# Band of the first attention: mask matmuls on TensorE, or a minimum on VectorE for the odd heads

## The edit

For the odd heads the two mask matmuls of a unit of scores are left out, and its first score matmul starts the accumulation. VectorE instead takes, in place, the smaller of each exponential and a limit, which is 3e38 inside the band and 0 outside. The limit is made once from the mask. Value products wait for these minima and come one unit of scores later. The copies and additions of output halves move by one to three units. The maxima keep their masks.

```diff
@@ ScalarE: the exponentials
                     nc.scalar.activation(prob[:, st, hd], bank(n % 2), ACT.Exp, scale=SCALE).then_inc(q["ex"], 1)
-                    if k % 2 and n % KT == 6:
+                    if k % 2 and n % KT == 7:
                         copy_half(k, 0)
-                    if k and k % 2 == 0 and n % KT == 2:
+                    if k and k % 2 == 0 and n % KT == 3:
                         copy_half(k - 1, 1)
@@ VectorE: the maxima
+                def band(n):
+                    k, st, hd = n // KT, n % KT // G, n % G
+                    if hd % 2:
+                        dve.wait_ge(w_bd, 1)
+                        dve.wait_ge(q["ex"], n + 1)
+                        cells = prob[:, st, hd].rearrange("p (t s) -> p t s", s=P)
+                        nc.vector.tensor_tensor(cells, cells, in_band[:].unsqueeze(1).broadcast_to([P, 4, P]),
+                                                ALU.min).then_inc(w_dm, 1)
+
+                dve.wait_ge(s_cst, 48)
+                nc.vector.tensor_scalar(in_band[:], b_("band_a")[:, 0:P], 0.0, 3e38, ALU.is_ge, ALU.mult).then_inc(w_bd, 1)
                 for m in range(MAX_UNITS * len(PASSES)):
...
                     n = m - MAX_AHEAD
-                    if n > 0 and n // KT % 2 == 1 and n % KT == 5:
+                    if n >= KT:
+                        band(n - 1)
+                    elif n in (1, 3, 5):
+                        band(n)
+                    if n > 0 and n // KT % 2 == 1 and n % KT == 7:
                         add_half(n // KT, 0)
-                    if n > KT and n // KT % 2 == 0 and n % KT == 1:
+                    if n > KT and n // KT % 2 == 0 and n % KT == 4:
                         add_half(n // KT - 1, 1)
                     if k == len(PASSES) - 1 and u == KT // 2:
                         first_numerators(AW)
+                last = KT * (len(PASSES) - 2)
+                band(last - 1)
                 step(len(PASSES) - 1)
+                band(last + 1)
+                band(last + 3)
                 add_half(len(PASSES) - 3, 1)
+                for n in range(last + 5, KT * len(PASSES), 2):
+                    band(n)
@@ TensorE: scores and value products
-                    masks(o)
+                    if hd % 2 == 0:
+                        masks(o)
...
-                                     ks[0:rows, hd, PAD + at:PAD + at + HB], qs[0:rows, hd, at:at + w], False, j == 3)
+                                     ks[0:rows, hd, PAD + at:PAD + at + HB], qs[0:rows, hd, at:at + w],
+                                     hd % 2 == 1, j == 3)
...
                 def values(k, st):
                     pe.wait_ge(q["ex"], KT * k + G * (st + 1))
+                    pe.wait_ge(w_dm, 2 * (2 * k + st + 1))
...
-                    if i == 1 and k:
+                    if i == 2 and k:
                         values(k - 1, 1)
-                    if i == 5:
+                    if i == 6:
                         values(k, 0)
```

More of the change, by code:

```diff
@@ L130, in build @@
         fm = sb("fm", [P, 128], F32)
+        in_band = sb("in_band", [P, P], F32)
         g_kv = sb("g_kv", [P, 3 * KVH * D], F32)
@@ L355, in build @@
         w_s = sem("max_scores")
+        w_bd = sem("band_limit_made")
+        w_dm = sem("odd_heads_banded_by_vector")
         w_oc = sem("win_out_copied")
```

## The program it belongs to

```python
def _sliding_window_attention(q, k, v, win):
    b, h, s, d = q.shape
    nb = s // win
    scale = 1.0 / jnp.sqrt(jnp.float32(d))
    ...
    scores = jnp.einsum('bhnqd,bhnkd->bhnqk', qb, k2) * scale
    qi = jnp.arange(win)[:, None]
    kj = jnp.arange(2 * win)[None, :]
    delta = qi - kj + win
    valid = (delta >= 0) & (delta <= win)
    ...
    slopes = jnp.exp2(-(jnp.arange(H, dtype=jnp.float32) + 1.0) * 8.0 / H)
    bias = slopes[:, None, None] * delta.astype(jnp.float32)
    scores = jnp.where(valid..., scores + bias[None, :, None], -jnp.inf)
    p = jax.nn.softmax(scores, axis=-1)
    out = jnp.einsum('bhnqk,bhnkd->bhnqd', p, v2)
    return out.reshape(b, h, s, d)
x = x + _L0_attn_a_ref(_layernorm(x, axis=-1), L0_attn_a_w_in, L0_attn_a_w_out)
```

## Where the time went without the edit

| what | before |
| --- | --- |
| time, median of 3 runs | 926.99 us (920.41 to 937.02) |
| profiled execution | 917.55 us, its span 915.7 us |
| TensorE busy | 860.1 us (94%) |
| ScalarE busy | 523.9 us (57%) |
| VectorE busy | 505.5 us (55%) |
| GpSimd busy | 174.5 us (19%) |
| first and last start of the 64 exponentials | 52.1 and 131.9 us |

### One profiled run, no edit

One profiled execution on the slowest core, in us unless ns is written; L12 is line 12 of the kernel. 1 busy time (PEld: TensorE's weight loads), 2 busy tenths in 40 slices (PEclk: granted clock), 3 DMA queues, 4 the chain that ended last, 5 costly groups with the idle time before them and its releaser, 6 DMA issues.

```text
span 915.7 us, 18543 instructions
## 1 busy us (share of the span) xinstructions
PE 860.1 (94%) x7792; PEld 404.8 (44%) x7807; DVE 505.5 (55%) x824; ACT 523.9 (57%) x754; POOL 174.5 (19%) x179
## 2 busy tenths in 40 slices
PE   7789989889999989989999999998999999999998
PEld 3567653423333335764443434443333333443443
DVE  3476635623334364884665535546888886143554
ACT  6134454689999955746665631247577665454121
POOL 3201012250001024320010320001335342014000
PEclk9999999989999999999999999999999999999999
DMA  7653224142121001000000066200212100005630
GB/s 191 233 146 114 71 86 186 61 128 89 47 82 58 1 24 59 4 4 1 0 0 1 1 152 147 75 0 8 110 68 93 73 22 1 0 1 117 151 116 36
DMA packets 25820, 63.16 MB, mean 69 GB/s; under 512 B 7132, under 2 KB 7580, under 8 KB 24316
## 3 DMA queue, kind: packets, MB, share of 16 engines
q1 hardware_dynamic: 24764, 59.76, 22.0%
q10 hardware_dynamic: 972, 2.20, 0.7%
HBM read 43.26 MB, written 5.87 MB: 54 GB/s over the span
## 4 chain that ended last, share of the span: by engine, by line
PE 63%; ACT 21%; DVE 6%; issue 6%; DMA 2%; POOL 2%; SPq 1%; ACTq 0%; DVEq 0%; POOLq 0%
PE ps L1779 62%; ACT work L1100 10%; ACT nrr L946 2%; ACT nrr L948 2%; ACT nsq L939 1%; DVE mxq L1396 1%; ACT work L1027 1%; POOL work L775 1%; ACT nrr L956 1%; ACT work L1129 1%; ACT nrr L953 1%; DMA stf<-aux 1%; DMA stf<-scr_k 0%; DMA x<-in_x 0%; PE ps L2233 0%
## 5 line engine op out<-in xcount | busy, mean ns | idle before, releaser
L1779 PE MATMUL ps<-work,vbuf 64*32 64x128 f32 (+6 forms) x2992 | 188.8, 401 | 3.0 <-ACT work L1027 1.2
L1779 PE MATMUL ps<-hz,wsb 128*128 128x512 f32 (+1 forms) x352 | 158.7, 600 | 7.0 <-ACT work L1201 4.4
L1100 ACT ACTIVATE work<-ps 128x1024 f32<-128x1024 f32 x144 | 132.3, 1498 | 2.9 <-PE ps L1779 2.9
L1779 PE MATMUL ps<-four 32*128 32x512 f32 (+3 forms) x768 | 107.3, 415 | 4.5 <-DMA four<-q_low 1.8
L1779 PEld LDWEIGHTS ps<-four 32*128 32x128 f32 x768 | 54.2, 184 | 110.8 <-issue 53.2
L1779 PEld LDWEIGHTS ps<-hz,wsb 128*128 128x128 f32 (+1 forms) x352 | 61.8, 187 | 83.6 <-issue 68.0
L1208 ACT ACTIVATE work<-ps 128x512 f32<-128x512 f32 x48 | 28.7, 597 | 117.2 <-PE ps L1779 117.2
L1162 ACT ACTIVATE work<-ps 128x1024 f32<-128x1024 f32 x72 | 73.6, 1024 | 36.5 <-PE ps L1779 36.4
L1779 PE MATMUL ps<-bsb 128*64 128x512 bf16 (+1 forms) x374 | 81.5, 386 | 10.6 <-DVE mxq L1396 3.6
L1466 DVE TENSOR_TENSOR work<-work,csb 128x1024 f32<-128x1024 f32 (+1 forms) x40 | 41.5, 1038 | 90.1 <-ACT work L1100 90.1
L1779 PE MATMUL ps<-work,wsb 128*128 128x512 f32 (+1 forms) x176 | 86.9, 603 | 1.0 <-DVE work L1693 1.0
(11 more groups left out here) (212 smaller groups left out, 1171.4 us busy)
## 6 DMA issues: line engine op xcount, KB each, us to landing
stf<-scr_w SPq DMA_DIRECT2D x32, 256.0 KB, 4.9
stf<-scr_w SPq DMA_DIRECT2D x64, 128.0 KB, 3.2
four<-scr_g SPq DMA_DIRECT2D x32, 128.0 KB, 2.7
four<-q_high SPq DMA_DIRECT2D x32, 128.0 KB, 2.3
four<-q_low SPq DMA_DIRECT2D x32, 128.0 KB, 2.0
stf<-scr_q SPq DMA_DIRECT2D x12, 192.0 KB
wsb<-in_w SPq DMA_DIRECT2D x1, 2192.0 KB, 12.6
rq<-in_rq SPq DMA_DIRECT2D x2, 1024.0 KB, 9.8
```

The source lines that it names most:

```text
L1100: nc.scalar.activation(probs_of(n)[:, 2 * k:2 * k + 2].rearrange("p h s -> p (h s)"), two(slot(2 * n + k)), ACT.Exp, scale=SCALE).then_inc ...
L1779: return nc.tensor.matmul(o, l, r, start=start, stop=stop, skip_group_check=True)
```

## Expected

TensorE set the pace; the minima were to move the limit to VectorE, coupled with TensorE. Five passes lose 10.5 us, the first breaks even, the last two gain 1: net 10 us slower, 937 us, range 923 to 948.

## Measured

Run time went up by 0.8%.

| what | before | after |
| --- | --- | --- |
| time, median of 20 runs | 924.29 us (916.24 to 937.02) | 928.76 us (924.85 to 942.11) |
| ratio to before | | 1.008 (95% interval 1.0057 to 1.0102), slower, by less than 2% |
| profiled execution | 917.55 us, its span 915.7 us | span 924.4 us |
| TensorE busy | 860.1 us | 858.9 us |
| VectorE busy | 505.5 us | 523.7 us |

The ratio is of about 7.4 us (0.008 x 924).

What follows compares the result with a forecast made beforehand.

Steps and rivals of the forecast that it cites:

- TensorE's own work stops setting the pace: Passes with maxima: 7.0 us of masks leave TensorE, 22 us of minima join VectorE, 10.3 us a pass against TensorE's 10.0.
- The price of a minimum: Each of 32 added 128x512 minima on VectorE takes 0.69 us, as a float32 addition does; 22 us in all.
- The coupling: Two banks hold maxima: TensorE waits about 1 us before each half for queued minima, then VectorE idles about 1 us.
- The size of a pass: A pass with maxima put at 13 us, an estimate; five passes x 2.1 = 10.5 us lost.
- The term that failed: VectorE's pass: 8 x 0.69 us of maxima, 1.4 maximum step, 0.65 addition, 4 x 0.69 minima, 10.3 us.
- The idle time: VectorE stands idle about 1 us while the value products of each half run on TensorE.
- One half's value products: On TensorE, the value products of one half of the output take about 1.5 us (102.71 to 104.23).
- The last two passes: Without maxima, TensorE saves 2 x 0.88 us and pays some 0.8 for the last minimum: 1 us gained.
- The first scored pass: The first pass of the stage about breaks even.
- the forecast's other side: VectorE's work fits between the products, its waits stay hidden, and 7 us of masks come off: 920 us.
- the forecast of 10 us: Net loss of the stage, 10 us, all of it showing because what follows waits for the stage's output.

## Review

### Why the prediction was right in direction, and where its steps missed

The main cause: each odd head's minimum, 0.68 us of VectorE, stood in VectorE's queue behind a maximum (and once a pass behind five more instructions), and TensorE's value products waited for it; while they ran, VectorE had no maximum to take, since only two banks hold them. The engines stood still in turn. In a pass of 11.86 us VectorE was busy for 9.15 us and TensorE for 9.38. With the same minima moved ahead of the maximum, five passes took 54.3 us, not 59.6, and 53.7 before the change. With the minima and their wait left out, and all else as changed, the stage took 78.1 us, against 88.1 with them and 81.7 before: they cost 10.0 us, the removed masks and the new order together gave 3.6, and 6.4 us of loss are left. The kernel before holds a pause of 1.8 us there that the changed one does not, and the changed one 0.84 us of a low clock; without both the loss is 7.4 us, an estimate. The measured loss of the whole kernel is 0.8% (0.57% to 1.02%), about 7.4 us.

1. That TensorE's own work stops setting the pace held. With the mask matmuls put back beside the minima, an undisturbed pass grew by 0.1 us for 0.88 us more work on TensorE. With each minimum cut to a quarter of its columns (0.28 us), the stage fell from 88.1 to 81.1 us. But VectorE's own work is not longer than TensorE's, as the forecast had it (10.3 us a pass against 10.0): it measured 9.15 us. The pace is set by the two waiting for each other.

2. The price of a minimum held: forecast 0.69 us from a float32 addition of the same size, measured 0.682 in the middle. The Trainium skill, page "VectorE: DVE Perf Modes", section on the TRN2 errata, gives (N + 151)/0.96 ns for a float32 addition of two tensors. Taken for a minimum, an estimate, that is 691 ns for 512 columns and 291 for 128, and the measured 682 and 283 agree within 3%.

3. The coupling was seen rightly: products waited for a minimum behind queued maxima (from about 90.9 to 91.6 us in the trace), and VectorE then idled 1.23 us while they ran. That this is most of the loss, the kernel with each minimum moved ahead of the maximum shows: 5.2 of 5.9 us came back in five passes. The ratio of that kernel to the kernel before, 1.0083 (1.0019 to 1.0146), does not show a gain, but it was taken at a low granted clock. Executions with a mean of 0.992 or more took 917.1 to 920.6 us with it, 925.5 to 926.6 with the change as it was, and 914.9 to 921.0 before.

4. The size of a pass missed. The forecast was 13 us, 2.1 us more than before; it took 11.9, 1.2 more (59.6 - 53.7 = 5.9 us for five, not 10.5). The term that failed is VectorE's work, 10.3 us. It added up the recorded lengths of the instructions, 0.69 us for each of twelve, but one behind another they start 0.60 us apart, which is 1.1 us less in a pass; measured, VectorE was busy for 9.15 us. The idle time was not overrated: forecast about 1 us at each half, measured 1.23 to 1.34. (One half's value products were put at 1.5 us, from a place where TensorE also stood still for 0.17 us; others took 1.0 to 1.13. The forecast's idle time does not follow from that number.)

5. The last two passes, without maxima, were forecast to gain 1 us: 1.76 from the masks less 0.8 for the last minimum. Measured, from the last step to the last addition, they lost 0.55 (16.54 us, 15.99 before). Up to the end of the last exponential they gained 1.17 us and not 1.76; the trace shows TensorE waiting for ScalarE between scores there (0.25 us ahead of the unit at 131.55, for one), whose exponentials take 0.60 us and free one of two banks each. The last minimum cost 0.88: the last exponential ended 0.06 us before its products before the change, and 0.94 us before them after it. The remaining 0.84 us is none of the forecast's terms: the last products took 1.86 us in place of 1.02, at a granted clock of 0.50 for most of them. In the trace of the kernel with the minimum first and no such fall, the same stretch took 15.34 us.

6. The first scored pass was forecast to break even: 12.05 us after, 12.02 before. That is in part luck, since the pass before holds the pause of 1.8 us.

7. That all masks are worth their full 7.0 us once nothing hinders them, the forecast's other side, failed. Even without any minimum 3.6 us came off the stage, and the whole time shows no gain. Part of the rest is the new order: TensorE waits for VectorE to read the transposed maxima, 3.0 us in five passes, where value products used to fill that time. In return the additions no longer stand in VectorE's queue waiting 0.87 us for ScalarE's copy.

8. Not of the change, as far as is known: in the two profiled executions the stage began 1.2 us later after it, after a longer wait for a load of keys (2.3 us in place of 0.7). Later stages took 782.4 us, and 781.4 before; their first matmuls still ran at the low clock (1.28 us for eight, in place of 0.67).

So the forecast of 10 us comes near the measured 7.4 in part because misses offset each other: the five passes with maxima were put 4.6 us too long, and the last two 1.55 too short, of which 0.84 is the fall of the clock. The forecast of 937 us was added to a median of three runs, 927; over 20 runs the kernel before took 924.3.

### What to carry to other kernels

Work taken off the busiest engine is worth its length only while that engine stays the limit: add up the other engine's loop with the new work in it, per pass, before moving anything, and take the distance from start to start where its instructions follow closely, not their recorded lengths. Where two engines exchange work over two buffers, also walk through one pass, and ask behind what each new operation stands in its queue and what the other engine does meanwhile. Put work that consumers wait for ahead of an instruction that will itself wait. And take a unit's length from several places of the timeline, since one place may hold a pause or a low clock.

### What the runs showed of the hardware that was not expected

- A minimum of two tensors in SBUF took up to 1.58 us when GpSimd worked at the same time, against 0.68 otherwise. In the changed kernel's timeline:

```profile
129.22 2.85 POOL L838 TENSOR_SCALAR aux<-nsq,csb 128x1024 f32<-128x1024 f32 x1 [1.52 <-DVE nsq L1394]
129.29 1.58 DVE L1402 TENSOR_TENSOR work<-work,in_band 128x512 f32<-128x512 f32 x1 [0.17 <-ACT work L1030]
```

  The other one so hit took 1.25 us at 93.94, with the same GpSimd instruction running from 93.54. Two maxima at 95.12, which read PSUM, took 1.28 us under it, as they do without it (at 82.68). With the minima cut to 128 columns, the two that met it took 0.76 and 0.99 us, against 0.28. The Trainium skill, page "SBUF — State Buffer", section "SBUF: two separate sides", says that an operation of VectorE with two inputs in SBUF and one of GpSimd that reads SBUF exclude each other through a shared port for the whole instruction. The trace agrees as to which pairs collide, but not as to how long, and here the measurement decides: the minimum lost 0.9 us, and not the 2.85 us of the GpSimd instruction, and the next minimum, at 131.60, took its usual 0.69 us although the record of that instruction runs to 132.07.

- TensorE paused for 0.8 to 2.5 us without a wait that the trace shows in this stage in seven of the eight traces (1.82 us before the change at 59.93, 2.45 with the masks put back beside the minima, none over 0.2 in the changed kernel). In the kernel with the new order alone, all masks and no minima, a pause of 2.00 us was followed by a lower granted clock:

```profile
70.00:80.00 10.00, 9.25 (x252) 6.78 (x233) 7.10 (x15) 5.09 (x10) 0.65 (x2) 1.00 0.46 123
80.00:90.00 10.00, 7.55 (x163) 5.37 (x171) 4.57 (x10) 2.46 (x5) 0.00 (x0) 0.75 0.29 80
90.00:100.00 10.00, 9.56 (x277) 7.48 (x261) 5.40 (x9) 5.04 (x9) 3.48 (x3) 0.91 0.27 72
```

  The column PEclk falls from 1.00 to 0.75 and 0.91, a mixture of the levels of 2.4 and 1.2 GHz. The pass with the pause took 13.98 us and the next 12.28, beside 10.3 for undisturbed ones. What starts a pause stays open.

- The granted clock also fell at the end of the stage in the changed kernel's trace. The last value products before the change, then after it, and the stretch in which they ran:

```profile
132.51 1.09 PE L1779 MATMUL ps<-work,vbuf 64*32 64x128 f32 x64 [1.23 <-ACT work L1027]
```

```profile
139.29 1.93 PE L1803 MATMUL ps<-work,vbuf 64*32 64x128 f32 x64 [1.58 <-DVE work L1402]
```

```profile
core 0: us, PE busy (x) PEld busy (x) DVE busy (x) ACT busy (x) POOL busy (x), PEclk, DMA share, GB/s
140.00:142.00 2.00, 2.00 (x56) 1.19 (x44) 0.03 (x1) 0.60 (x1) 0.00 (x0) 0.50 1.05 426
```

  TensorE had stood still for 1.58 us before them, waiting for the last minimum. The same 64 matmuls then ran at 1.2 GHz for the most part and kept it until 141.15, 1.86 us in place of 1.02. With each minimum moved ahead of the maximum, one of two traces had the same fall after the same wait and the other did not; with the masks put back it did not come either, after a wait of 1.59 us. So the wait alone does not decide it, and how many executions have the fall is not shown.
